# Running six of the eight experts of a routed feed-forward layer on gathered rows instead of on every token

**Profiler page.** One profiled execution on the slowest core, in us unless ns is written; L12 is line 12 of the kernel. 1 busy time (PEld: TensorE's weight loads), 2 busy tenths in 40 slices (PEclk: granted clock), 3 DMA queues, 4 the chain that ended last, 5 costly groups with the idle time before them and its releaser, 6 DMA issues.

```text
span 540.1 us, 12640 instructions
## 1 busy us (share of the span) xinstructions
PE 457.3 (85%) x4442; PEld 350.5 (65%) x4442; DVE 385.0 (71%) x1202; ACT 293.8 (54%) x769; POOL 213.6 (40%) x319
## 2 busy tenths in 40 slices
PE   4997784999999975799999999764785596999995
PEld 4664773768888863576666666533484385788885
DVE  5577957589887865799898989674584757655555
ACT  2664551777878712578787787618743261322220
POOL 4795833343433132556656566120581301112110
PEclk9999796899999996899999999976999696999999
DMA  8934000014222400101111200000000000011011
GB/s 231 279 86 138 22 23 1 0 40 139 89 93 93 136 0 0 41 5 39 40 42 39 83 16 2 1 2 0 3 21 2 0 1 1 1 39 50 29 39 39
DMA packets 32128, 25.72 MB, mean 48 GB/s; under 512 B 3960, under 2 KB 29000, under 8 KB 32080
## 3 DMA queue, kind: packets, MB, share of 16 engines
q1 hardware_dynamic: 31360, 24.89, 16.0%
q10 hardware_dynamic: 720, 0.20, 0.2%
HBM read 24.53 MB, written 0.56 MB: 46 GB/s over the span
## 4 chain that ended last, share of the span: by engine, by line
PE 48%; DVE 16%; ACT 11%; POOL 11%; issue 11%; DMA 1%; POOLq 0%; DVEq 0%; SPq 0%; ACTq 0%
PE bank L375 12%; PE bank L1137 7%; PE bank L1405 5%; ACT r L1556 3%; POOL rstd L523 2%; PE bank L1246 2%; POOL r L704 2%; ACT r L1518 2%; DVE h L787 2%; PE bank L827 2%; PE bank L1217 2%; ACT r L1590 2%; DVE r L861 2%; DVE head_max L860 1%; DVE r L1862 1%
## 5 line engine op out<-in xcount | busy, mean ns | idle before, releaser
L375 PE MATMUL bank<-parts 128*128 128x512 f32 x384 | 98.2, 408 | 2.4 <-DVE r L1982 1.2
L375 PEld LDWEIGHTS bank<-parts 128*128 128x128 f32 x384 | 72.7, 195 | 23.4 <-DVE r L1982 4.9
L1556 ACT ACTIVATE r<-r,e_min 128x257 f32<-128x257 f32 x128 | 63.3, 498 | 4.8 <-DVE e_min L1862 4.5
L1518 ACT ACTIVATE r<-bank,b_now 128x512 f32<-128x512 f32 x64 | 44.4, 697 | 15.1 <-PE bank L375 15.1
L1862 DVE CUSTOM_DVE_ANT_0 r<-bank,r 128x257 f32<-128x257 f32 x128 | 46.8, 422 | 2.3 <-PE bank L1233 1.3
L1632 ACT ACTIVATE r<-bank 128x512 f32<-128x512 f32 x32 | 19.2, 599 | 50.7 <-PE bank L375 50.7
L523 POOL TENSOR_TENSOR rstd<-var_eps,minus_half 128x4 f32<-128x4 f32 (+1 forms) x14 | 16.8, 1207 | 74.3 <-DVE var_eps L774 56.5
L587 POOL CAST parts<-w 128x512 fp32r<-128x512 f32 x16 | 10.0, 625 | 87.4 <-DMA w<-in_L_ffn_V 41.3
L1982 DVE TENSOR_TENSOR r<-bank,r 128x512 f32<-128x512 f32 x32 | 22.1, 692 | 23.5 <-ACT r L1632 23.4
L796 PE MATMUL bank<-ident,h 128*128 128x128 f32 x48 | 12.4, 408 | 29.7 <-DVE h L787 29.5
L704 POOL TENSOR_SCALAR r<-r 128x257 f32<-128x257 int32 x32 | 36.0, 1125 | 0.0
(11 more groups left out here) (366 smaller groups left out, 1195.5 us busy)
## 6 DMA issues: line engine op xcount, KB each, us to landing
r<-in_mask_Bx1x1xS_ik SPq DMA_DIRECT2D x8, 514.0 KB, 3.8
r<-in_ctx SPq DMA_DIRECT2D x8, 512.0 KB, 7.5
w<-in_L_ffn_w SPq DMA_DIRECT2D x16, 256.0 KB, 3.7
r<-token_weights SPq DMA_DIRECT2D x8, 512.0 KB, 3.9
r<-in_mask_BxSxS_ik SPq DMA_DIRECT2D x2, 514.0 KB, 6.6
w<-in_L_ffn_W SPq DMA_DIRECT2D x8, 128.0 KB, 2.2
w<-in_L_ffn_V SPq DMA_DIRECT2D x8, 128.0 KB, 2.3
w<-in_L_ffn_W_out SPq DMA_DIRECT2D x8, 128.0 KB, 2.2
```

Of the source, the lines that this page charges most:

```text
L375: i = nc.tensor.matmul(out, w1_part(slot, w)[:, cols_].bitcast(fp32r), gx(x_part(a), g).bitcast(fp32r), start=n == 0, stop=n == 2)
L1518: nc.scalar.activation(hidden(slot)[:, c, g * GW:(g + 1) * GW], bank[n % 4][:, :], ACT.Gelu, bias=b1_now[:, slot, c:c + 1]).then_inc(sem(" ...
L1556: i = nc.scalar.activation(e_probs[b][:, g, :], e_probs[b][:, g, :], ACT.Exp, bias=e_min[:, n:n + 1], scale=-1.0, accum_out=e_sum[:, n:n + 1])
```

**Starting point.**

- median of three runs: 542.44 us
- the profiled execution's own time: 541.79 us
- its span in the profile: 540.1 us
- busy TensorE (matmul): 457.3 us, 85%
- busy VectorE: 385.0 us, 71%
- busy ScalarE: 293.8 us, 54%
- busy GpSimd: 213.6 us, 40%
- all experts of the second layer, from first product to the last add: 455.5 to 537.0 us

**Computes.**

```python
CAPACITY = 2 * N_TOKENS * TOP_K // N_EXPERTS      # 2 * 512 * 2 // 8 = 256
N = Bq * Tq                                       # 1024 here
router_logits = x_flat @ router_w.T + router_b
top_vals, top_ids = jax.lax.top_k(router_logits, TOP_K)     # 2 of 8 experts
top_probs = jax.nn.softmax(top_vals, axis=-1)
for e in range(N_EXPERTS):
    tok, slot = jnp.nonzero(top_ids == e, size=CAPACITY, fill_value=(N, 0))
    w = probs_pad[tok, slot][:, None]
    xin = x_pad[tok]                              # 256 x 128
    a = xin @ W[e]                                # 256 x 256
    b = xin @ V[e]
    y = a * (b * jax.nn.sigmoid(b)) @ W_out[e]
    out = out.at[tok].add(y * w)
return x + out
```

**Patch.** Experts 0 and 1 stay as they were, but add straight to `x`. Experts 2 to 7 run on 256 slots each. The normalised tokens and their eight kept weights lie side by side in `hx` (136 numbers per token). VectorE works out, from the ranks, a target row for each token and choice; GpSimd then issues 16 indirect DMAs (8 tiles x 2 choices), which scatter rows of `hx` to the buffer `slot_x` in DRAM; targets of tokens that were not kept, or that belong to experts 0 and 1, lie out of bounds and are left out. `slot_x` is zeroed early in the program. When all 16 have landed, one DMA loads the six experts' slots (1536 rows of 544 bytes) into `slot_in`. Each slot expert then takes two transposes, 12 split products of 256 columns, 4 down products, a weighting with a split into high and low, and 8 products of 512 columns with one-hot matrices (slot against token), which add the results up, transposed, in two PSUM banks for all six experts. The one-hot matrices are built by VectorE from slot numbers by token, which go through DRAM and come back to all partitions in six broadcast loads. At the end the sum is copied, transposed and added to `x`. GpSimd splits W and V of experts 2 to 7 after it has issued the scatters.

The diff, cut to its core (a semaphore's renaming and the tables of counts are left out):

```diff
+DENSE = 2
+ROW = D + NE
+SLOTS = CAPACITY // P
+FAR = 1e6
...
+        slot_x = nc.dram_tensor("slot_x", [(NE - DENSE) * CAPACITY, ROW], fp32).ap()
+        slot_rows = nc.dram_tensor("slot_rows", [NE, TOKENS], fp32).ap()
+        g_onehot = [[parts[:, i * TOKENS:(i + 1) * TOKENS] for i in range(SLOTS)], [hidden_high[1][0][:, :], hidden_high[1][3][:, :]]]
+        slot_y = rounded_in("aT", TOKENS)
...
+        hx = r6[:, 0:TILES * ROW].rearrange("p (t c) -> p t c", t=TILES)
+        slot_in = r6[:, TILES * ROW:TILES * ROW + (NE - DENSE) * SLOTS * ROW].rearrange("p (i s c) -> p i s c", i=NE - DENSE, s=SLOTS)
+        rows_sb = ctxT[:, :, :].rearrange("p b k -> p (b k)")
+        slot_rowsT = rows_sb[0:NE, (NE - DENSE) * TOKENS:(NE - DENSE + 1) * TOKENS]
...
+            sp.wait_ge(sem("constants"), 1)
+            clear_rows = slot_x.rearrange("(p m) c -> p m c", p=P)
+            sp.dma_start(clear_rows, zeros[:, :].unsqueeze(1).broadcast_to(list(clear_rows.shape))).then_inc(sem("g_cleared"), 16)
...
-            with sp.Fori(1, NE // 2) as pair_of_experts:
-                e = 2 * pair_of_experts
-                for slot in range(2):
-
-                    sp.wait_ge(*nth("g_w1_split", 2 * (e + (slot - 1))))
-                    load_gated(e + slot, slot)
-                    sp.wait_ge(*nth("g_down", 2 * (e + (slot - 1))))
-                    load_gated_out(e + slot, slot)
+            for e in range(DENSE, NE):
+                sp.wait_ge(*nth("g_w1_split", 2 * (e - 1)))
+                load_gated(e, e % 2)
+                if e == DENSE + 1:
+                    sp.wait_ge(*nth("g_w_tokenT", GROUPS))
+                    sp.dma_start(slot_rows, slot_rowsT).then_inc(sem("g_weights_stored"), 16)
+                    sp.wait_ge(*nth("g_weights_stored", 16))
+                    for i in range(NE - DENSE):
+                        sp.dma_start(rows_sb[:, i * TOKENS:(i + 1) * TOKENS],
+                                     slot_rows[DENSE + i:DENSE + i + 1, :].broadcast_to([P, TOKENS])).then_inc(sem("g_rows_loaded0"), 16)
+                    sp.wait_ge(*nth("g_down", 2))
+                    load_gated_out(DENSE, DENSE % 2)
+                    sp.wait_ge(sem("g_scattered"), 16 * 2 * TILES)
+                    sp.dma_start(slot_in, slot_x.rearrange("(i s p) c -> p i s c", p=P, s=SLOTS)).then_inc(sem("g_rows_loaded1"), 16)
+                if e > DENSE:
+                    sp.wait_ge(*nth("g_down", 2 * (e - 1)))
+                    load_gated_out(e, e % 2)
...
-            pool_split_other_w1(gp, "g")
+            gp.wait_ge(sem("g_cleared"), 16)
+            gp.wait_ge(sem("g_target"), 1)
+            for t in range(TILES):
+                for k in range(2):
+                    at = k * TILES + t
+                    nc.gpsimd.indirect_dma_start(slot_x, bass.IndirectOffsetOnAxis(target_u[:, at:at + 1], 0), hx[:, t, :], None,
+                                                 bounds_check=(NE - DENSE) * CAPACITY - 1, oob_is_err=False).then_inc(sem("g_scattered"), 16)
+            for e in range(DENSE, NE):
+                pool_split_w1(gp, "g", e, e % 2)
...
-                    i = nc.vector.scalar_tensor_tensor(moe[:, t, :], bank[4 + g][:, j * P:(j + 1) * P],
-                                                       w_token[:, :, :].rearrange("p e t -> p (e t)")[:, bass.ds(e * TILES + t, 1)],
-                                                       moe[:, t, :], ALU.mult, ALU.add)
+                    i = nc.vector.scalar_tensor_tensor(x[:, t, :], bank[4 + g][:, j * P:(j + 1) * P], hx[:, t, D + e:D + e + 1], x[:, t, :], ALU.mult, ALU.add)
                 i.then_inc(sem(ph + "_acc"), 1)
...
+                    if first and n == 2:
+                        ranks()
...
+            def ranks():
+
+                pe.wait_ge(sem("g_before"), 1)
+                pe.wait_ge(sem("g_picked_before"), TILES)
+                nc.tensor.matmul(bank[6][:, 0:TILES * NE], before[:, :], picked[:, :, :].rearrange("p t e -> p (t e)"), start=True, stop=False)
+                nc.tensor.matmul(bank[6][:, 0:TILES * NE], ones[:, :], picked_before[:, :, :].rearrange("p t e -> p (t e)"),
+                                 start=False, stop=True).then_inc(sem("g_rank"), 1)
...
+            def turn_slots(i):
+
+                if i == 0:
+                    pe.wait_ge(*nth("g_rows_loaded1", 16))
+                    pe.wait_ge(*nth("g_acc", 2 * DENSE - 1))
+                else:
+                    pe.wait_ge(*nth("g_low", i))
+                for k in range(SLOTS):
+                    n = nc.tensor.transpose(bank[4][:, k * P:(k + 1) * P], slot_in[:, i, k, 0:D], ident[:, :])
+                n.then_inc(sem("g_hT_p"), 1)
+
+            def slots_up(i):
+
+                e, slot = DENSE + i, i % 2
+                pe.wait_ge(*nth("g_w1_split", 2 * e + 2))
+                pe.wait_ge(*nth("g_low", i + 1))
+                pe.wait_ge(sem("g_hidden"), 4 * DENSE + (i - 1 if i >= 2 else 0))
+                for half in (1, 0):
+                    for c in range(2):
+                        cols_ = slice(half * DH + c * P, half * DH + (c + 1) * P)
+                        for n, (w, a) in enumerate(((0, 0), (0, 1), (1, 0))):
+                            k = nc.tensor.matmul(bank[2 * slot + half][:, c * CAPACITY:(c + 1) * CAPACITY], w1_part(slot, w)[:, cols_].bitcast(fp32r),
+                                                 x_of(slot, a).bitcast(fp32r), start=n == 0, stop=n == 2)
+                        k.then_inc(sem("g_up"), 1)
+
+            def slots_down(i):
+
+                e, slot = DENSE + i, i % 2
+                pe.wait_ge(*nth(f"g_w2_loaded{slot}", 8 * (e - slot) + 16))
+                pe.wait_ge(sem("g_hidden"), 4 * DENSE + i + 1)
+                if i == 0:
+                    pe.wait_ge(*nth("g_acc", 2 * DENSE))
+                else:
+                    pe.wait_ge(*nth("g_weighted", 2 * i))
+                for k in range(SLOTS):
+                    for c in range(2):
+                        at = c * CAPACITY + k * P
+                        n = nc.tensor.matmul(bank[5][:, k * P:(k + 1) * P], hidden(slot)[:, 0, at:at + P], w2[:, slot, c, :], start=c == 0, stop=c == 1)
+                    n.then_inc(sem("g_down"), 1)
+
+            def combine(i):
+
+                pe.wait_ge(*nth("g_weighted", 2 * i + 2))
+                pe.wait_ge(*nth("g_mask", SLOTS * (i + 1)))
+                if i == 0:
+                    pe.wait_ge(*nth("g_w_tokenT", GROUPS))
+                for g in range(GROUPS):
+                    for k in range(SLOTS):
+                        for part in range(2):
+                            n = nc.tensor.matmul(bank[6 + g][:, :], y_of(i % 2, part)[:, k * P:(k + 1) * P].bitcast(fp32r),
+                                                 g_onehot[i % 2][k][:, g * GW:(g + 1) * GW].bitcast(fp32r),
+                                                 start=i == 0 and k == 0 and part == 0, stop=i == NE - DENSE - 1 and k == SLOTS - 1 and part == 1)
+                    n.then_inc(sem("g_out"), 1)
+
...
             gated_up(0, 0, True)
-
-            pe.wait_ge(sem("g_before"), 1)
-            pe.wait_ge(sem("g_picked_before"), TILES)
-            nc.tensor.matmul(bank[6][:, 0:TILES * NE], before[:, :], picked[:, :, :].rearrange("p t e -> p (t e)"), start=True, stop=False)
-            nc.tensor.matmul(bank[6][:, 0:TILES * NE], ones[:, :], picked_before[:, :, :].rearrange("p t e -> p (t e)"),
-                             start=False, stop=True).then_inc(sem("g_rank"), 1)
+            pe.wait_ge(*nth("g_w_token", 1))
+            for g in range(GROUPS):
+                for j in range(TPG):
+                    i = nc.tensor.transpose(bank[6 + g][0:NE, j * P:(j + 1) * P], row_of[:, g * TPG + j, :], ident[:, :])
+                i.then_inc(sem("g_w_tokenT_p"), 1)
             gated_up(1, 1, False)
             gated_down(0, 0)
-            with pe.Fori(1, NE // 2) as pair_of_experts:
-                e = 2 * pair_of_experts
-                gated_up(e, 0, False)
-                gated_down(e - 1, 1)
-                gated_up(e + 1, 1, False)
-                gated_down(e, 0)
-            gated_down(NE - 1, 1)
+            gated_down(1, 1)
+            turn_slots(0)
+            for i_ in range(NE - DENSE):
+                slots_up(i_)
+                if i_:
+                    combine(i_ - 1)
+                if i_ + 1 < NE - DENSE:
+                    turn_slots(i_ + 1)
+                slots_down(i_)
+            combine(NE - DENSE - 1)
+            for g in range(GROUPS):
+                pe.wait_ge(*nth("g_oT", g + 1))
+                for j in range(TPG):
+                    i = nc.tensor.transpose(bank[g][:, j * P:(j + 1) * P], silu_b(2 + g)[:, j * P:(j + 1) * P], ident[:, :])
+                i.then_inc(sem("g_projected"), 1)
...
-            with a_.Fori(0, NE // 2) as pair_of_experts:
-                for k in range(8):
-                    n = k % 4
```

(157 more changed lines are left out.)

10 lines of the change are left out of this document (4 added, 6 removed).

**Predicted.** TensorE was taken to set the pace, once scattered slots arrive: ready near 493 us plus a 37 us slot stage gives 530 against 536.4, less about 2 us for the clock, net gain about 4.5; predicted 538 us, range 526 to 550.

**After the run.** Run time went down by 1.6%.

The kernel takes 534.09 us (median of four runs, 533.07 to 534.63) where the kernel before took 543.01 us over its four runs (542.14 to 544.34). The ratio is 0.9838, with a 95% interval of 0.9816 to 0.9859: 1.6% faster, some 8.9 us. The profiled execution took 533.73 us, its span is 531.9 us, against 540.1 us before.

What follows compares the result with a forecast made beforehand.

Steps and rivals of the forecast that it cites:

- The scatters decide when the slot experts can start, at 1.2 us each: GpSimd issues 16 scatters in order from about 465 us, 1.2 us each: 19 us, to 484.
- The danger that the prediction named, 2 us a scatter: Scatters on GpSimd cost 2 us instead of 1.2; rows come 13 us later, all on the path: about 551 us.
- Slots in SBUF near 493 us, dense experts done near 480, 13 us idle: After the scatters, landing adds 2.5 us and the slot load 6; TensorE idles about 13 us between dense and slot experts.
- A slot expert takes 5.3 us: 4.9 us of products and 0.4 us of hand-overs: One turn on TensorE: up 1.5 us, one-hot 2.0, down and turning 1.4, plus hand-overs; VectorE and ScalarE hide.
- Some 5 us to fill and drain, and 2 us for a clock that falls in the idle stretch: Slot stage: first and last pipeline steps add some 5 us; TensorE's clock falling after idling loses about 2 us.
- End of the work at 530, or 532 with the clock: End of the experts' stage: slots ready at 493 plus 37 us gives 530, against 536.4 before; clock loss about 2 us.

**Why the prediction was right in direction and low in size.**

The main cause of the outcome: with six of the eight experts on 256 slots instead of 1024 tokens, a converted expert takes 4.70 us of the chain instead of 9.41 us; six of these save 28 us. TensorE loses 13.3 us of that waiting for the first slots, and about 7 us to fill and drain the new pipeline, while the filling and draining around the dense experts shrank from 6.2 to 4.7 us (81.5 less eight times 9.41, and 23.5 less twice 9.41). The stage went from 81.5 to 72.2 us, the kernel from 543.01 to 534.09 us.

Point by point, each step of the prediction first:

- **The scatters decide when the slot experts can start, at 1.2 us each.** Right. They start 1.27 us apart on GpSimd, in order (0.97 us and 0.30 us between). With half of them issued, the idle stretch fell from 13.32 to 5.87 us and the kernel took 527.78 us; with five of the six broadcast loads left out it stayed at 13.13 us and the kernel at 535.05 us. So GpSimd's issue sets when the last scatter starts, and the traffic of the broadcasts does not; the scatter's landing and the slot load follow. The danger that the prediction named, 2 us a scatter, did not come. The Trainium skill's page "DMA: Bandwidth & Descriptors", section "Latency and other measured facts", gives about 1 us to the first byte of a DMA that GpSimd issues and names GpSimd's emission as the reason; the trace fits that, with 0.97 us for the row of a scatter.
- **Slots in SBUF near 493 us, dense experts done near 480, 13 us idle.** Right, 493.75, 480.44 and 13.3 us. Counted from the stage's first product the slots came after 36.8 us where 37.5 us was forecast. That it is so close is in part luck, since the terms were off both ways: the first scatter started after 10.0 us (9.5 to the targets in the forecast), the 16 took 20.7 us (19), the last landed 1.2 us after its row ended (2.5, for which the prediction had no row), and the slot load took 4.89 us (6).
- **A slot expert takes 5.3 us: 4.9 us of products and 0.4 us of hand-overs.** This is the step that failed in size. A turn takes 4.70 us, and both terms were too large by 0.3 us. The products need 4.61 us: up 1.66 where 1.5 was forecast, one-hot 1.84 for 2.0, down and turning 1.11 for 1.4, which are 10 instructions of 0.11 us and not 12. Of the hand-overs 0.09 us is left, because TensorE runs the one-hot products of the expert before while ScalarE and VectorE finish the hidden layer of this one. Six turns are 3.6 us shorter than forecast, most of the 4.4 us by which the gain was undersized. The cover is thin: with four of the eight one-hot products left out, a turn fell only to 4.23 us, because TensorE then waits 0.5 us for VectorE, which builds two one-hot matrices (1.41 us) before it splits the next slots.
- **Some 5 us to fill and drain, and 2 us for a clock that falls in the idle stretch.** The sum was right: 35.4 us less six turns of 4.70 us is 7.2 us. The mechanism was only half right. The granted clock did fall to 0.50, the lower of its two levels (1.2 GHz), while TensorE was idle (0.50 from 486 us on, after it had stopped at 480.44), and the first up products took 2.90 us against 1.66 us later. But with TensorE kept busy for 12.4 us of the stretch, by 112 products without use, the clock fell in the filling of the pipeline instead, and the slot stage became only 0.4 us shorter.
- **End of the work at 530, or 532 with the clock.** It came at 529.16, though the stage began 1.4 us later: 72.2 us after the first product, where 76.5 us was forecast with the clock's loss, 3.6 us of the difference from the turns and 0.7 from the earlier slots. The kernel's 534.09 us lie inside the range of 526 to 550.

**What to carry to other kernels.**

Computing only the routed rows does not pay by the share of work removed alone, but by that less the time that the rows take from routing to SBUF: here 28 us of TensorE's time were saved and 13.3 us were paid back waiting for 16 scatters in a row on one engine, a landing and a load. Dense work costs nothing as far as it lies in that wait: with four experts dense instead of two the wait fell to 1.4 us and the stage was 3.0 us shorter still (one profile each; the kernel's 532.58 us against 534.09 us lies within the spread). But dense work must not hold the rows up: in that run the slot load stood on the sync queue behind a weight load that waited for a dense expert, and the slots came 43.7 us after the first product instead of 36.8. So price the serial issue first (count of indirect DMAs times the cadence in the trace), then choose how much stays dense to cover it, and look at what stands ahead of the load on its queue.

**What the runs showed of the hardware.**

- A scatter on GpSimd takes a little longer beside some work of VectorE. Two scatters beside the building of the first one-hot matrices (481.54 to 482.96) took 1.21 and 1.07 us, all others but the first (1.25 us) 0.97 to 0.98 us, and in the four other runs in which scatters met these matrices such a scatter took 1.05 to 1.20 us. Beside VectorE's adds of a dense expert's output, which read PSUM (482.87 to 485.02), the scatter at 484.10 took 0.97 us. No run tests the cause. The Trainium skill's page "SBUF — State Buffer", section "SBUF: two separate sides", says that GpSimd cannot write descriptors while VectorE runs an operation that takes their shared port. The trace fits that in direction, but not as a full stop: the matrices take 1.42 us, and the scatters became 0.34 us longer in all, of 20.7 us.
- A scatter's landing depends on what else is on the DMA engines: from its start to its landing the median was 3.1 us for the 16 of the change, a part of which ran beside six broadcast loads, 2.3 us for 16 with one broadcast load, and 5.3 us for the eight of the run with half of them, five of which started after the first of six broadcast loads.
- The granted clock can fall while TensorE is busy again: with the wait filled by products without use to 492.86 us it was still 1.00 through 494 to 495 us, and 0.50 at 496 to 497 us, where TensorE was busy all the time. With four experts dense, where TensorE had waited only 1.43 us for the slots, it was 1.00 to 503 us and 0.50 from 504 to 507 us.
